# The R, K, V spike scan of half B in 32 segments of 8 tokens in place of 16 segments of 16

**Profiler page.** How to read it: one execution, slowest core, us unless ns; L and a number is a source line. 1 busy time by engine, 2 the same in 40 slices (tenths; PEclk the granted TensorE clock), 3 DMA queues, 4 the chain that set the end, 5 groups by cost and what they waited for, 6 DMA issues and landing times.

```text
span 197.4 us, 3220 instructions; the slowest of 8 cores (196.7 to 197.4 us)
## 1 busy us (share of the span) xinstructions
PE 155.1 (79%) x1015; PEld 122.7 (62%) x1021; DVE 151.7 (77%) x624; ACT 68.5 (35%) x188; POOL 29.6 (15%) x66
## 2 busy tenths in 40 slices
PE   7899979999999997772006963766889699889992
PEld 2656769998999964431003432232689589689991
DVE  2686598666599999689999988989997873647662
ACT  4279033333455422227000173001345424344330
POOL 4248790000300003120000200004000000300000
PEclk9999999999999999999555799699999969999999
DMA  5898000000000000000000000000000000000000
GB/s 118 210 336 292 20 2 0 3 2 0 3 0 2 0 3 0 3 0 0 0 0 2 0 3 0 0 0 0 0 3 3 0 0 5 0 27 0 5 0 27
DMA packets 2818, 5.27 MB, mean 27 GB/s; under 512 B 368, under 2 KB 1648, under 8 KB 2672
## 3 DMA queue, kind: packets, MB, share of 16 engines
q1 hardware_dynamic: 2800, 5.06, 8.7%
HBM read 4.80 MB, written 0.26 MB: 26 GB/s over the span
## 4 chain that ended last, share of the span: by engine, by line
PE 44%; DVE 35%; ACT 8%; issue 7%; POOL 4%; POOLq 0%; DVEq 0%; ACTq 0%
PE down_bank L425 11%; DVE seg_v L1227 8%; PE down_bank L316 6%; DVE warm_u L1217 5%; DVE hidden L1158 4%; PE up_a L304 3%; PE up_b L304 2%; PE up_b L306 2%; DVE rkv_u L1217 2%; PE up_b L305 2%; ACT f_steps L790 2%; PE up_a L305 2%; PE up_a L306 2%; DVE experts_f L1253 2%; PE side L310 2%
## 5 line engine op out<-in xcount | busy, mean ns | idle before, releaser
L425 PE MATMUL down_bank<-down_w,hidden 128*128 128x128 f32 x256 | 35.3, 282 | 2.2 <-DVE acc L1173 1.1
L316 PE MATMUL down_bank<-warmer 128*128 128x512 bf16 x113 | 33.3, 431 | 2.9 <-ACT wrong_sink L749 1.4
L425 PEld LDWEIGHTS down_bank<-down_w,hidden 128*128 128x128 f32 x256 | 32.1, 196 | 3.7 <-issue 3.5
L316 PEld LDWEIGHTS down_bank<-warmer 128*128 128x128 bf16 x118 | 12.2, 108 | 17.3 <-issue 8.5
L1227 DVE SCALAR_TENSOR_TENSOR seg_v<-warm_u 128x64 f32<-128x64 f32 (+2 forms) x106 | 21.1, 212 | 1.2
L688 ACT ACTIVATE silu<-up_a 128x256 f32<-128x256 f32 x32 | 12.3, 386 | 27.4 <-PE up_a L306 22.8
L304 PE MATMUL up_a<-x_hi,experts_lo 128*128 128x256 f32 x56 | 18.8, 337 | 2.0 <-DVE hidden L1158 1.9
L488 PE MATMUL side<-mismatch,ones_b 128*1 128x256 bf16 x16 | 3.4, 324 | 21.4 <-DVE mismatch L1283 15.3
L1158 DVE TENSOR_TENSOR hidden<-silu,up_a 128x256 f32<-128x256 f32 x32 | 13.3, 417 | 7.3 <-ACT silu L688 7.2
L304 PE MATMUL up_b<-x_hi,experts_lo 128*128 128x256 f32 x64 | 18.5, 289 | 0.5 <-DVE hidden L1158 0.4
L306 PE MATMUL up_b<-x_lo,experts_hi 128*128 128x256 f32 x64 | 18.3, 285 | 0.0
(11 more groups left out here) (238 smaller groups left out, 316.0 us busy)
## 6 DMA issues: line engine op xcount, KB each, us to landing
experts_f<-in_experts SPq DMA_DIRECT2D x4, 512.0 KB, 10.3
down_w<-in_down SPq DMA_DIRECT2D x1, 1024.0 KB, 12.4
x_tok<-in_x SPq DMA_DIRECT2D x1, 256.0 KB, 3.0
attn_w<-in_attn_w SPq DMA_DIRECT2D x1, 256.0 KB, 5.0
rkvo_w<-in_rkvo SPq DMA_DIRECT2D x1, 256.0 KB, 10.0
lif_w<-in_lif_w SPq DMA_DIRECT2D x1, 256.0 KB, 10.6
lif_f<-in_lif_w SPq DMA_DIRECT2D x1, 256.0 KB, 12.3
out_x<-moe_out SPq DMA_DIRECT2D x2, 128.0 KB, 1.8
```

The costliest lines, as they stand in the source:

```text
L316: mm(bank[:], warmer[:, 0:P], warmer[:], start=True, stop=True)
L425: last = mm(down_bank[:, at * C:(at + 1) * C], hidden[:, e % 2, c, j * P:(j + 1) * P], down_w[:, e, c], start=(c == 0), stop=(c == CHUNKS ...
```

**Old kernel.**

| | before |
|---|---|
| median of 3 runs (lowest to highest) | 201.23 us (201.19 to 201.36) |
| profiled execution, its own time | 199.15 us |
| its span, slowest core | 197.4 us |
| spans of the eight cores | 196.7 to 197.4 us |
| PE busy | 155.1 us (79%) |
| DVE busy | 151.7 us (77%) |
| ACT busy | 68.5 us (35%) |
| chain of waits, share of PE / DVE | 44% / 35% |

**Reference program.**

```python
def lif_step(v, x_t):
    v = v + (x_t - v) * TAU_INV          # 0.5
    s = spike(v - V_TH)                  # 1.0
    v = v * (1.0 - s)
    return (v, s)

def step(carry, inp):                    # R, K, V: 128 features each
    h, vr, vk, vv = carry
    r_in, k_in, v_in = inp
    vr, r = lif_step(vr, r_in)
    vk, k = lif_step(vk, k_in)
    vv, v = lif_step(vv, v_in)
    h = h * DECAY + k * v
    return ((h, vr, vk, vv), r * h)
...
x1 = layernorm(residual + yT @ Wo)
s1 = lif_scan(x1 @ W1 + b1)              # 512 neurons
ffn_out = lif_scan(s1 @ W2 + b2)
return layernorm(x1 + ffn_out)
```

**Modification.** The generator of half B is made with segments of 8 tokens. A half step then is two operations, one on V (one column of 32 segments) and one on R and K (two columns of 32), where it was one on all three columns of 16 segments. The scan has 18 + 8 = 26 steps, 51 half steps, where it had 18 + 16 = 34 steps, 67 half steps. The last fixed count ahead of the alternation is 17 where it was 18.

```diff
@@ -1382,12 +1382,12 @@
             z_stats(B)
             go_on(rkv_a)
             rkv_check(A)
-            rkv_b = rkv_segments(B, LONG)
+            rkv_b = rkv_segments(B, SHORT)
             go_on(rkv_b, 8)
             running.append(rkv_b)
             x1_stats(A)
             go_on(rkv_b, 6)
-            go_on(rkv_b, 18)
+            go_on(rkv_b, 17)
             ffn_a = ffn_segments(A, LONG)
             alternate(ffn_a, rkv_b)
             go_on(rkv_b)
```

**After the run.** The edit cost 1.6% of the run time.

The changed kernel took 204.47 us as the median of its runs, beside 201.3 us for the kernel before in the same runs: a ratio of 1.0165, with a 95% interval of 1.0137 to 1.0193 (the two medians alone give 1.0157). In the profiled execution the eight cores spanned 199.0 to 202.7 us; the median of the eight went from 197.1 to 200.25 us.

The account below looks back on a forecast made before the run. VectorE was taken to bound the kernel through its two spike scans. A 4.6 us delay, less 1.1 us from the earlier check and 0.4 us given back, made +3.1 us: 204.3 us, range 203.0 to 205.5 us.

Parts of the forecast that it names:

- A half step of 8-token segments alone: Half B's R, K, V scan ahead of the first alternation: 0.30 us per half step of two operations, 23 left.
- the products of the forecast, 6.9 and 6.2 us: Half steps ahead of the first alternation: 23 x 0.30 us against 24 x 0.26 us, so it starts some 0.5 us later.
- A round of three operations: First alternation: 18 rounds of 0.42 us, 7.6 us, in place of 33 x 0.28 = 9.2 us.
- Half B's check: After the first alternation: starts about 1.1 us earlier, as may everything up to filling half B's feed-forward input.
- The 15 half steps were to cost 4.6 us: Second alternation: half A's feed-forward scan has 15 more half steps at 0.305 us ahead of half A's spikes.
- The 15 half steps by which half B's feed-forward scan was ahead: Beside TensorE's second mixture: these had filled gaps, so only 0.4 us is given back.
- the sum of +3.1 us: Whole kernel: spikes of half A 3.5 us later, less 0.4 us given back; slower by over 0.2% at 0.88.
- The strongest way to a faster kernel: Second mixture: half B's gained half steps shorten it by 4.6 us, leaving 1.1 us gain, 200.1 us; faster by over 0.2% 0.08.

**Why the prediction was right.**

The kernel became 3.2 us slower, 204.47 us for 201.3. The cause is that the first alternation, in which VectorE takes turns between half B's R, K, V scan and half A's feed-forward scan, lost 15 of its 33 rounds, and with them the place of 15 half steps of half A's feed-forward scan. These now come between the start of half B's feed-forward scan and half A's spikes: 5.91 us on core 6 where 1.32 us stood. It is shown by two kernels. The kernel before, with its own 16-token segments and operations but 18 rounds in place of 33, had the same 5.91 us there and took 204.14 us. And the changed kernel with 16 half steps less in half A's feed-forward scan had 1.02 us there and took 199.39 us, while the same cut made the kernel before no faster (202.09 us for 201.23). The two operations to a half step are not the main cause: with one operation in their place the changed kernel still took 203.78 us. TensorE's clock isn't either: core 6 has the whole loss at half A's spikes, and the two later stretches in which the clock was lowered, at means of 0.70 to 0.83, are as long as before (from the end of either half's feed-forward check to the next layer-norm statistics, 8.93 us in both kernels for half A, 10.21 and 10.18 us for half B).

The steps of the forecast of 204.3 us, for 204.47 measured, by core 6 of both traces (times of one step after another, from the layer-norm statistics of half A):

- A half step of 8-token segments alone was put at 0.30 us, and the first alternation 0.5 us later, though the products of the forecast, 6.9 and 6.2 us, are 0.7 us apart. It took 0.285 us, and the alternation started 0.36 us later.
- A round of three operations was put at 0.42 us, 18 of them at 7.6 us. The stretch took 7.94 us, 0.44 us a round, where the 33 rounds before took 9.44 us.
- Half B's check (the full scan that verifies its guessed R, K, V spikes) was to start 1.1 us earlier. It started 1.14 us earlier. This lead grew to 1.45 us by half B's feed-forward input, where 1.1 us had been put. The first 0.16 us came because half A's scan was behind: four of the half steps that fill the gap ahead of half B's layer-norm statistics were still of its warm-up, which come every 0.26 us and not every 0.30 us. The other 0.15 us came behind these statistics, nearly all of it ahead of ScalarE's next instruction (2.36 us after them, 2.50 before), where GpSimd works on the layer norm; why it was quicker these runs do not show.
- The 15 half steps were to cost 4.6 us ahead of half A's spikes. The stretch grew from 1.32 to 5.91 us, by 4.59 us. The spikes came 3.14 us later, not 3.5, because of the larger lead.
- The 15 half steps by which half B's feed-forward scan was ahead were to give back 0.4 us in the second mixture. This term was mis-sized; the forecast named no rows for it. The gain was 0.04 us up to half B's `mismatch`, the comparison that ends the check of its feed-forward spikes. From the mixture's input to half B's spikes 0.71 us were indeed saved, with 14 half steps there in place of 29. But 0.30 us had been lost ahead of that input, where half B's further scan had left its warm-up and its half steps took 0.30 us in place of 0.26; and 0.37 us was waited away after: VectorE's idle time between half B's spikes and the scan behind them grew from 1.63 to 2.00 us.

The two small errors, a lead put 0.35 us too small and a gain put 0.36 us too large, cancelled by luck, so the sum of +3.1 us held. The strongest way to a faster kernel, that the half steps gained by half B shorten the second mixture by the same 4.6 us, did not occur: in that stretch VectorE now idles for 1.01 us until TensorE and for 1.90 us until ScalarE have done their part; ahead of the same two instructions it had idled for 0.22 and 0.34 us, both until ScalarE. The 1.1 us of gain that it would have left is real, and shows when half A's scan in the changed kernel is made 16 half steps shorter: its spikes then come 1.54 us earlier than in the kernel before.

Why a lost round costs this much is seen in two spacings. A chain of dependent half steps advances every 0.26 us; two chains in alternation put one operation every 0.14 us. A round of the kernel before thus carried a half step of half A's scan for an additional 0.02 us, where each of the 15 now costs a round of 0.305 us of the second alternation, ahead of half A's spikes. The Trainium skill says (Perfetto Trace Analysis, Optimizing Scalar/DVE Operations) of the data-access overhead of such an operation that it is counted as time on the engine, and that "profiled instruction latency is about twice this, since the write-acknowledgement half overlaps with the next instruction". The trace agrees as to the overlap: these operations are listed with 0.21 to 0.23 us, yet in alternation the next one starts after 0.14 us.

**What to carry to other kernels.**

Where two dependent chains share an engine, the half steps of the second are nearly free only while the first lasts: shortening the first moves the second's work to wherever its result falls due. So a change to one of them is counted as the whole sum of half steps up to each deadline, with each stretch at its own pace, and fixed counts tuned for the old length are set anew with it. Work that got ahead in return is worth only what the stretch that it leaves was waiting for.

**What the runs showed of the hardware that had not been expected.**

The stride of an operand shows in the time of small VectorE operations. In the changed kernel with one operation of 128x96 to a half step, the one that reads every eighth token took 0.33 us and the one on packed tiles 0.26 us; on the feed-forward scan, where both read packed tiles of 128x64 in the warm-up, both took 0.22 to 0.23 us. This fits the smaller gain of this kernel, 203.78 us where 202.0 to 203.0 had been expected. The Trainium skill states (Advanced Engine Details and Errata, SBUF Cachelines) that accesses which each touch another 16-byte line are penalised. The trace agrees, with these 0.07 us for float32 elements 32 bytes apart; that the lines are the reason no run here tests.

One execution of one program leaves its eight cores far apart: 199.0 to 202.7 us in the changed kernel's profile. A spread of this size comes without the change too: the profile of before had the cores within 0.7 us, but in eleven further executions of it they lay 1.9 to 4.3 us apart. In the slowest core of the changed kernel's profile, core 1, VectorE idled 1.37 us for half A's feed-forward input ahead of the first alternation; TensorE, which makes it, had a granted clock of 0.65 from 88 to 92 us there, and of 1.00 in core 6. A second place is seen in windows of two cores of the changed kernel, from half A's `mismatch`, the end of its feed-forward check, to the next layer-norm statistics (length, busy us and instructions of PE, PEld, DVE, ACT and POOL, the granted clock of TensorE, share and GB/s of DMA; first core 0, then core 4):

```profile
127.20:136.10 8.90, 5.87 (x24) 2.51 (x25) 8.08 (x32) 0.47 (x2) 0.00 (x0) 0.81 0.00 1
```

```profile
127.00:137.60 10.60, 7.90 (x24) 3.42 (x25) 8.14 (x33) 0.47 (x2) 0.00 (x0) 0.50 0.00 1
```

The stretch with the same 24 matmuls of the same program took 1.65 us longer in core 4 (10.59 us between the two instructions, 8.94 in core 0; 8.93 to 9.78 us on the eight cores of before), where TensorE stood at the lower of its two levels throughout (0.50, 1.2 GHz). In both cores it had been busy for less than 1 us of the 6 us from 118 to 124 us (0.77 and 0.90). What decided between them these runs do not show.
